# A vision-transformer layer with mixture of experts on one core: the first image's work ahead of the second's and of the expert weights

## Chip, core and metric

One core of a Trainium2 chip. The metric is the device time in microseconds of one execution of the whole kernel; three executions of the kernel before are given with their median, and one more was recorded by the hardware profiler.

## What is computed

Four images of 5x128x128 are cut into 256 patches of 320 numbers each. Cut to what matters:

```python
h = patches @ W_tok                                  # (4, 256, 256)
h = (h - mean) * rsqrt(var + eps) * gamma            # "u"
z = layernorm(h)
zn = layernorm(z) * ln_w + ln_b
q, k, v = split(zn @ W_qkv + b_qkv)                  # 16 heads of 16
h = h + z + softmax(q k^T / 4) v @ W_proj + b_proj   # "h1"
x2 = layernorm(h)
p = softmax(x2 @ router_w); top 2 of 8 experts
h = h + sum over the two: p_e * (gelu(x2 @ w_in[e] + b_in[e]) @ w_out[e] + b_out[e])
```

## The kernel before

Everything runs in one program with five hand-written instruction streams (blocks `sync`, `gpsimd`, `scalar`, `vector`, `tensor`); each engine runs its own in the order written, and semaphores join them. A unit of work is one image of 256 tokens. The loop `for t in range(B + 1)` does image t's attention and, beside it, the experts of image t-1; images 0 and 1 are started ahead of the loop, in the lines that the change reorders.

To keep float32 accuracy on TensorE, an operand is split in a high half (a copy to the type fp32r) and a low half (the operand less its high half), and a product is three matmuls. Weights are split too: the attention weights `wa_hi` (ScalarE), `wa_lo` (DVE); the expert weights `wi_hi`, `wo_hi` (ScalarE, one instruction of 128x4096 each) and `wi_lo`, `wo_lo` (POOL: `wi_low` in two halves of four experts, `wo_low` in one piece). `q` and `k` are kept as three bfloat16 pieces (`piece[0..2]`), which DMAs place into `q_st` and `k_st`, six slots each: 12 DMAs of 128 KB per image (`stack(b)` on SP; for image 0 three of them, `BY_SWDGE`, on POOL, line 385). Scores of a head are one product over these slots, and can begin when all twelve have landed.

The way of an image: `tok` (TensorE L1001), `first_norm` on DVE (moments L623, `variances` L657, `u` L663, and `variances` L668, which raises `s_var`), `norm_factors` on POOL (a power, L309), `second_norm` on DVE (`zn`, L631), `zn_transposes` (L1011), `znT_out` (ScalarE L436, L437), `zn_split` (DVE L687, L689), `qk_product` (L980), `qk_out` (ScalarE L448 and L452), `pieces` (DVE L697, L702, L704), the stacking DMAs (SP L263), `scores` (L1058) with `head_max` on DVE (L732) for each of 16 heads, `max_piece` (DVE L742, L746, L748, L750: four tiny operations for each half of the heads), `max_transposes` (L1074) and a small DMA of the maxima into `q_st`, then `scores_t` (L1090), the exponentials (ScalarE L480), `pv` (L1106), projection, second norm, router. `residual(b)` on POOL (L316, L318, L320, L324) forms the residual for the projection's result, and needs `rowp`, the broadcast rows gamma and the biases.

Tiles share space: `probs` lies in `stage_i`, where `w_in` was loaded, so the first exponential waits for `s_wilo` (all of `wi_low`); `oT`, `weighted`, `acc` and `g` lie in `stage_o`, where `w_out` was loaded, so `o_out(0)` waits for `s_wolo`.

Before the change, after `norm_factors(0)` and `residual(0)`, POOL does `wi_low` of experts 0 to 3, the three stacking DMAs, `norm_factors(1)`, `residual(1)`, `wi_low` of experts 4 to 7 and all of `wo_low`. In image 0's part of the loop the order on TensorE is: scores of heads 0 to 3, `zn_transposes(1)`, the other scores, then `scores_t` in pairs, with `max_transposes(0, 1)` after pair 1 and `qk_product(1, 0)` after pair 2.

Of the kernel before, what the change touches and what calls it, by code (L numbers as in the profile page):

```python
# [29 lines left out]
F32 = mybir.dt.float32  # L30
# [3 lines left out]
ALU = mybir.AluOpType  # L34
ACT = mybir.ActivationFunctionType
AX = mybir.AxisListType.X

P = 128
B, N, D, H, DH, E = 4, 256, 256, 16, 16, 8
# [15 lines left out]
def build(nc, xT, w_tok, w_attn, w_in, w_out, columns, row_params, b_out, out):  # L55
    with ExitStack() as ctx:
# [186 lines left out]
        @block.sync  # L243
        def _(sp):
            def load_x(b):

                if b >= 1:
                    sp.wait_ge(s_xlo, b)
                sp.dma_start(x_raw[:], xT[:, :, b * N:(b + 1) * N]).then_inc(d_x, 16)

            def stack(b):

                if b >= 1:
                    sp.wait_ge(s_ST, H * b)
                for i, (st, table) in enumerate(((q_st, Q_PIECE), (k_st, K_PIECE))):
                    for pc in range(3):
                        if pc == 0:
                            sp.wait_ge(s_p0, 2 * b + i + 1)
                        else:
                            sp.wait_ge((s_p1, s_p2)[pc - 1][i], b + 1)  # L260
                        for s in range(SLOTS):
                            if table[s] == pc and not (b == 0 and (i, s) in BY_SWDGE):
                                sp.dma_start(slot(st, s), piece[pc][:, two(i), :]).then_inc(d_stack, 16)  # L263

            def max_rows(b, hh):
                sp.wait_ge(s_mrow, 2 * b + hh + 1)

                sp.dma_start(q_st[MROW:KSC, hh * 8:hh * 8 + 8, :], m_row[:]).then_inc(d_m[hh], 16)

            load_x(0)  # L270
            sp.dma_start(stage_a[:], w_attn).then_inc(d_wa, 16)
            sp.dma_start(stage_i[:], w_in).then_inc(d_wi, 16)
            load_x(1)
            sp.wait_ge(s_wt, 1)
            sp.dma_start(wo_raw, w_out).then_inc(d_wo, 16)
            load_x(2)
            stack(0)
            for t in range(B + 1):
                if t < B:
                    for hh in range(2):  # L280
                        max_rows(t, hh)
                if t + 1 < B:
                    stack(t + 1)
                if t + 3 < B:
                    load_x(t + 3)
                if 1 <= t < B:
                    sp.wait_ge(s_acc, E * t)
                    sp.dma_start(out_v[t - 1], acc[(t - 1) % 2][:]).then_inc(d_out, 16)
            for tt in range(NT):
                sp.wait_ge(s_acc, E * B + tt)  # L290
                sp.dma_start(out_v[B - 1, :, tt, :], acc[(B - 1) % 2][:, tt, :]).then_inc(d_out, 16)
            sp.wait_ge(d_out, 16 * (B - 1 + NT))

        @block.gpsimd
        def _(pool):
# [8 lines left out]
            def norm_factors(b):  # L304

                pool.wait_ge(s_var, b + 1)
                if b >= 1:
                    pool.wait_ge(s_zn, b)
                pool.tensor_tensor(factors[:], variances[:], nhalf3[:], ALU.pow).then_inc(s_factors, 1)  # L309

            def residual(b):

                pool.wait_ge(s_factors, b + 1)
                if b >= 2:
                    pool.wait_ge(s_h1, b - 1)
                pool.tensor_tensor(r_sum[:], r_h0, r_z, ALU.add).then_inc(pool_own, 1)  # L316
                n_own[0] += 1
                link(pool.tensor_tensor(shift[:], mv_u[:, :, 0], r_z, ALU.mult))  # L318
                for tt in range(NT):
                    ins = pool.tensor_scalar(resid[b % 2][:, tt, :], u[:, tt, :], r_sum[:, tt:tt + 1], shift[:, tt:tt + 1],  # L320
                                             ALU.mult, ALU.subtract)
                link(ins)
                for tt in range(NT):
                    ins = pool.tensor_tensor(resid[b % 2][:, tt, :], resid[b % 2][:, tt, :], bp, ALU.add)  # L324
                ins.then_inc(s_resid, 1)
# [24 lines left out]
                    pool.wait_ge(s_acc, E * b + e)  # L350
                pool.tensor_tensor(acc[b % 2][:], weighted[:], acc[b % 2][:], ALU.add).then_inc(s_acc, 1)

            def wi_low(experts, last=False):

                ins = pool.tensor_tensor(wi_lo[:, experts], wi_raw[:, experts], wi_hi[:, experts].bitcast(F32), ALU.subtract)
                if last:
                    ins.then_inc(s_wilo, 1)

            def wo_low():

                pool.tensor_tensor(wo_lo[:], wo_raw, wo_hi[:].bitcast(F32), ALU.subtract).then_inc(s_wolo, 1)

            n_weighted = [0]
            pool.memset(nhalf[:], -0.5).then_inc(s_nhalf, 1)
# [6 lines left out]
            pool.wait_ge(s_ones, 2)  # L371

            norm_factors(0)
            pool.wait_ge(d_rowp, 16)
            residual(0)
            pool.wait_ge(s_wihi, 1)
            wi_low(slice(0, 4))
            for i, s in BY_SWDGE:

                pc = (Q_PIECE, K_PIECE)[i][s]  # L380
# [3 lines left out]
                    pool.wait_ge((s_p1, s_p2)[pc - 1][i], 1)  # L384
                pool.dma_start(slot((q_st, k_st)[i], s), piece[pc][:, two(i), :]).then_inc(d_stack_pool, 16)
            norm_factors(1)
            residual(1)
            wi_low(slice(4, E), last=True)
            pool.wait_ge(s_wohi, 1)
            wo_low()  # L390
            for t in range(B + 1):
                now, front, moe = t < B, 1 <= t < B - 1, t >= 1

# [27 lines left out]
        @block.scalar  # L421
        def _(act):
            act.dma_start(wt_raw, w_tok).then_inc(d_wt, 16)
            act.dma_start(cols[:], columns).then_inc(d_cols, 16)
            act.dma_start(rowp[:], row_params.partition_broadcast(P)).then_inc(d_rowp, 16)
            act.dma_start(bo[:], b_out).then_inc(d_bo, 16)

            def znT_out(b):

                act.wait_ge(s_znTp, b + 1)  # L430
                if b == 0:
                    act.wait_ge(d_cols, 16)
                if b >= 1:
                    act.wait_ge(s_znlo, b)
                    act.wait_ge(s_znhi, b)
                act.activation(znT[:, 0, :], half(ps_tok(b), 0), ACT.Identity, bias=lnb[:, 0:1], scale=lnw[:, 0:1])  # L436
                act.activation(znT[:, 1, :], half(ps_tok(b), 1), ACT.Identity, bias=lnb[:, 1:2],  # L437
                               scale=lnw[:, 1:2]).then_inc(s_znT, 1)

            def qk_out(b, i):  # L440


                act.wait_ge(s_qkp, 2 * b + i + 1)
                if b >= 1:
                    act.wait_ge(d_stack, stacked(b))
                    act.wait_ge(s_rem[i], b)
                for m in range(2):
                    last = act.activation(piece[0][:, 2 * i + m, :], half(ps_qk(b, i), m), ACT.Identity,  # L448
                                          bias=bqk[:, 2 * i + m:2 * i + m + 1])
                last.then_inc(s_p0, 1)  # L450
                for m in range(2):
                    last = act.activation(qk[:, 2 * i + m, :], half(ps_qk(b, i), m), ACT.Identity,  # L452
                                          bias=bqk[:, 2 * i + m:2 * i + m + 1])
                last.then_inc(s_qkf, 1)
# [86 lines left out]

            act.wait_ge(d_wa, 16)
            act.activation(wa_hi[:, :, 0:OR + E], wa_raw, ACT.Copy).then_inc(s_wahi, 1)
            act.wait_ge(d_wi, 16)
            act.activation(wi_hi[:], wi_raw, ACT.Copy).then_inc(s_wihi, 1)
            act.wait_ge(d_cols, 16)
            act.activation(ident_b[:], ident, ACT.Copy).then_inc(s_identb, 1)
            znT_out(0)
            act.wait_ge(d_wo, 16)
            act.activation(wo_hi[:], wo_raw, ACT.Copy).then_inc(s_wohi, 1)  # L550
            qk_out(0, 0)
            qk_out(0, 1)
            for t in range(B + 1):
                now, front, moe = t < B, 1 <= t < B - 1, t >= 1

# [56 lines left out]
        def _(dve):  # L612
# [22 lines left out]
            def split_x(b):  # L635
                dve.wait_ge(d_x, 16 * (b + 1))
                if b >= 1:
                    dve.wait_ge(s_tok, b)
                link(dve.tensor_copy(x_hi[:], x_raw[:]))
                dve.tensor_tensor(x_lo[:], x_raw[:], x_hi[:].bitcast(F32), ALU.subtract).then_inc(s_xlo, 1)  # L640
# [226 lines left out]

            first_norm(0, lambda: (wa_low(slice(0, OV), slice(0, 1)), wa_low(slice(0, OV), slice(1, 2))))
            second_norm(0)
            split_x(1)  # L870
            wa_low(slice(OV, OR + E), slice(0, NC))
            zn_split(0)
            first_norm(1)
            pieces(0, 0)
            pieces(0, 1)
            v_out(0)
            head_max(0, 0)
            head_max(0, 1)
            second_norm(1)
            for t in range(B + 1):  # L880
                now, front, moe = t < B, 1 <= t < B - 1, t >= 1

# [93 lines left out]
        def _(pe):  # L976
# [243 lines left out]

            tok(0)
            zn_transposes(0)
            tok(1)
            qk_product(0, 0)
            qk_product(0, 1)
            v_product(0)
            for t in range(B + 1):
                now, front, moe = t < B, 1 <= t < B - 1, t >= 1
# [189 lines left out]
```

## Time and profile before

| | |
|---|---|
| three executions | 289.75, 291.09, 291.34 us; median 291.09 |
| the profiled execution, own time | 290.44 us |
| its span in the trace | 288.4 us |
| busy: PE, DVE, ACT, POOL | 219.8, 170.5, 143.1, 103.5 us |
| TensorE weight loads (PEld) | 179.6 us |
| mean granted TensorE clock | 0.899 of full |
| DMA | 10237 packets, 15.18 MB, 53 GB/s in the mean |

The page cuts the span into 40 slices of 7.21 us; slice 0 is the first. The chain of waits is followed back from the last instruction, and names at each step what released it. In a timeline each line is a start, a duration, the engine, the source line, the operation with output and inputs, and in brackets the idle time before it with what ended it. Where x stands behind a row, the duration covers that many instructions.

### The profile page before, as it was taken

The page shows a single profiled execution, that of the slowest core. Times are in us where ns is not written, and L with a number is a line of the kernel's source. Part 1 is how long each engine was busy: PE and PEld are TensorE (multiplying, and loading weights), DVE is VectorE, ACT ScalarE, POOL GpSimd, SP SyncE. Part 2 cuts the span into 40 slices and gives each one's busy share as a digit, 9 for nine tenths or more (in the row PEclk, how much of TensorE's full clock was granted, in tenths as well). Part 3 has the DMA queues.
Part 4 walks back from the last instruction along what each step waited for, and adds up shares of the span by engine and source line. Part 5 has one row for each costly group of instructions (what it writes and reads, how often), then busy time and mean ns, then how long its engine had stood idle before and what let it go on. Part 6 is the DMA issues. An engine that isn't in the chain of part 4 may idle for free.

```text
span 288.4 us, 4596 instructions
## 1 busy us (share of the span) xinstructions
PE 219.8 (76%) x1696; PEld 179.6 (62%) x1696; DVE 170.5 (59%) x396; ACT 143.1 (50%) x275; POOL 103.5 (36%) x85
## 2 busy tenths in 40 slices
PE   1548011889744989999868988999859789969996
PEld 1448000346542869659857876599757655959995
DVE  4587719966734777436974774257759700665424
ACT  1268000154400556687565175786553868639362
POOL 6088999000000027173313350715206500333341
PEclk9999555558976699999997799999999999999999
DMA  7991960000493000000590100003911000001001
GB/s 238 396 333 35 137 66 1 2 2 2 87 124 59 0 4 0 4 1 2 117 103 2 36 5 2 0 2 65 140 17 39 3 2 2 0 2 36 3 0 36
DMA packets 10237, 15.18 MB, mean 53 GB/s; under 512 B 1040, under 2 KB 9496, under 8 KB 9832
## 3 DMA queue, kind: packets, MB, share of 16 engines
q1 hardware_dynamic: 9640, 13.68, 22.7%
q0 software_dynamic: 144, 0.39, 1.2%
q10 hardware_dynamic: 432, 0.83, 1.0%
q8 instruction: 13, 0.21, 0.3%
q14 instruction: 8, 0.07, 0.1%
HBM read 7.45 MB, written 1.05 MB: 29 GB/s over the span
## 4 chain that ended last, share of the span: by engine, by line
PE 53%; DVE 16%; DMA 14%; issue 6%; ACT 4%; SPq 4%; POOL 1%; ACTq 0%; POOLq 0%; DVEq 0%
PE bank L980 20%; DMA k_st<-piece 9%; PE bank L1211 8%; PE bank L1106 5%; PE bank L1090 5%; SPq L263 4%; PE bank L1058 4%; DMA rowp<-row_params_dram 4%; DVE neg_max L732 4%; PE bank L1217 4%; PE bank L1001 3%; DVE zn L631 3%; ACT stage_i L480 2%; PE bank L1172 1%; DVE variances L657 1%
## 5 line engine op out<-in xcount | busy, mean ns | idle before, releaser
L341 POOL TENSOR_TENSOR g_lo<-stage_o,g_hi 128x512 fp32r<-128x512 f32 x31 | 40.7, 1312 | 93.6 <-ACT g_hi L528 68.8
L732 DVE TENSOR_REDUCE neg_max<-bank 128x2 f32<-128x512 f32 x64 | 41.8, 684 | 24.1 <-PE bank L1058 23.8
L1058 PE MATMUL bank<-k_st,q_st 96*128 96x256 bf16 x128 | 25.9, 325 | 26.6 <-DMA k_st<-piece 23.4
L480 ACT ACTIVATE stage_i<-bank 128x512 f32<-128x512 f32 x64 | 34.6, 593 | 19.7 <-PE bank L1090 19.7
L980 PE MATMUL bank<-x2T_hi,wi_hi 128*128 128x256 f32 x128 | 39.1, 305 | 0.0
L980 PE MATMUL bank<-x2T_lo,wi_hi 128*128 128x256 f32 x128 | 37.2, 291 | 0.0
L980 PE MATMUL bank<-x2T_hi,wi_lo 128*128 128x256 f32 x128 | 37.1, 290 | 0.0
L522 ACT ACTIVATE stage_o<-bank,cols 128x256 f32<-128x256 f32 x64 | 26.8, 474 | 15.2 <-PE bank L980 14.8
L1058 PEld LDWEIGHTS bank<-k_st,q_st 96*128 96x128 bf16 x128 | 10.5, 107 | 37.2 <-DMA k_st<-piece 24.3
L1211 PE MATMUL bank<-wo_hi,g_hi 128*128 128x256 f32 x128 | 27.9, 300 | 0.4 <-DVE stage_o L762 0.4
L762 DVE SCALAR_TENSOR_TENSOR stage_o<-bank,gate,stage_o 128x256 f32<-128x256 f32 x46 | 20.1, 477 | 13.5 <-PE bank L1217 13.5
L1090 PE MATMUL bank<-q_st,k_st 99*128 99x256 bf16 x128 | 22.9, 293 | 5.3 <-ACT stage_i L480 3.8
L1211 PE MATMUL bank<-wo_lo,g_hi 128*128 128x256 f32 x128 | 26.0, 285 | 0.0
L1217 PE MATMUL bank<-wo_hi,g_lo 128*128 128x256 f32 x128 | 26.0, 285 | 0.0
L980 PEld LDWEIGHTS bank<-x2T_hi,wi_hi 128*128 128x128 f32 x128 | 25.4, 199 | 0.5
L980 PEld LDWEIGHTS bank<-x2T_hi,wi_lo 128*128 128x128 f32 x128 | 25.5, 199 | 0.0
L980 PEld LDWEIGHTS bank<-x2T_lo,wi_hi 128*128 128x128 f32 x128 | 25.3, 198 | 0.0
L528 ACT ACTIVATE g_hi<-stage_o 128x512 fp32r<-128x512 f32 x32 | 20.3, 634 | 4.1 <-PE bank L1217 3.2
L1211 PEld LDWEIGHTS bank<-wo_hi,g_hi 128*128 128x128 f32 x128 | 20.0, 193 | 2.8 <-issue 2.4
L1211 PEld LDWEIGHTS bank<-wo_lo,g_hi 128*128 128x128 f32 x128 | 20.1, 193 | 0.0
L1217 PEld LDWEIGHTS bank<-wo_hi,g_lo 128*128 128x128 f32 x128 | 20.1, 193 | 0.0
L1090 PEld LDWEIGHTS bank<-q_st,k_st 99*128 99x128 bf16 x128 | 9.4, 101 | 17.0 <-ACT stage_i L480 12.4
(137 smaller groups left out, 449.4 us busy)
## 6 DMA issues: line engine op xcount, KB each, us to landing
q_st<-piece SPq DMA_DIRECT2D x24, 128.0 KB, 3.7
k_st<-piece SPq DMA_DIRECT2D x21, 128.0 KB, 5.9
stage_i<-w_in_dram SPq DMA_DIRECT2D x1, 2048.0 KB, 14.0
stage_o<-w_out_dram SPq DMA_DIRECT2D x1, 2048.0 KB, 14.1
x_raw<-xT_dram SPq DMA_DIRECT2D x4, 336.0 KB, 6.0
stage_a<-w_attn_dram SPq DMA_DIRECT2D x1, 1032.0 KB, 8.6
out_dram<-stage_o SPq DMA_DIRECT2D x3, 256.0 KB, 2.2
rowp<-row_params_dram ACTq DMA_DIRECT2D x1, 384.0 KB, 11.1
```

Of the source, the lines that this page charges most:

```text
L341: pool.tensor_tensor(g_lo[e % 2][:], g[e % 2][:], g_hi[e % 2][:].bitcast(F32), ALU.subtract).then_inc(s_glo, 1)
L480: act.activation(probs[:, h % (2 * G), :, :], both(ps_t[h % 2]), ACT.Exp, scale=SCALE).then_inc(s_exp, 1)
L522: last = act.activation(g[e % 2][:, hc, :], half(ps_hidden(b, e), hc), ACT.Gelu_apprx_tanh, bias=bin_[:, e, hc:hc + 1])
L528: act.activation(g_hi[e % 2][:], g[e % 2][:], ACT.Copy).then_inc(s_ghi, 1)
L732: dve.tensor_reduce(neg_max[:, :, h], both(ps_s[h % 2]), AX, ALU.max, negate=True).then_inc(s_max, 1)
L762: ins = dve.scalar_tensor_tensor(out=a[:, tt, :], in0=half(ps_expert(b, e), tt), scalar=gate[b % 2][:, tt, e:e + 1], in1=a[:, tt, :], op0= ...
L980: mm = pe.matmul(o, w, x, start=(i == 0), stop=(i == len(pairs) - 1))
L1058: mm = pe.matmul(half(ps_s[h % 2], tt), q_st[0:MROW, h, tt * P:(tt + 1) * P], k_st[0:MROW, h, :], start=True, stop=True)
L1090: mm = pe.matmul(half(ps_t[h % 2], tt), k_st[0:KSC, h, tt * P:(tt + 1) * P], q_st[0:KSC, h, :], start=True, stop=True)
L1106: mm = pe.matmul(ps_pv(b, gr // 2)[32 * j:32 * j + 32, (gr % 2) * N:(gr % 2 + 1) * N], v_aug[:, tt, h, :], probs[:, h % (2 * G), tt, :], s ...
L1211: pe.matmul(o, g_hi[e % 2][:, hc, t_], w[:, e, hc, :], start=(i == 0), stop=False)
L1217: mm = pe.matmul(o, g_lo[e % 2][:, hc, t_], wo_hi[:, e, hc, :], start=False, stop=(hc == NC - 1))
```

## The change

Nothing is computed otherwise. The diff moves and cuts instructions at the head of each engine's stream:

- SP issues the second image's load ahead of that of `w_in`; the former waits until the first image is split (`s_xlo`), and so now does the latter.
- ScalarE's queue loads `rowp` ahead of `cols`; ScalarE does `znT_out(0)` and both `qk_out(0, .)` ahead of `ident_b`, `wi_hi` and `wo_hi`.
- POOL waits for `s_znlo` of image 0 ahead of `residual(0)`, does the three stacking DMAs and `norm_factors(1)` next, then `wi_low` in eight instructions, `residual(1)`, and `wo_low` in eight.
- DVE does the last part of `wa_low` and `zn_split(0)` ahead of `split_x(1)`, `pieces(0, .)` ahead of `first_norm(1)`, and `second_norm(1)` ahead of the first two `head_max`.
- TensorE does `qk_product(0, .)` ahead of `tok(1)`.

```diff
             load_x(0)
             sp.dma_start(stage_a[:], w_attn).then_inc(d_wa, 16)
+            load_x(1)
             sp.dma_start(stage_i[:], w_in).then_inc(d_wi, 16)
-            load_x(1)
             sp.wait_ge(s_wt, 1)
...
-            def wi_low(experts, last=False):
+            def wi_low(e):
-                ins = pool.tensor_tensor(wi_lo[:, experts], wi_raw[:, experts], wi_hi[:, experts].bitcast(F32), ALU.subtract)
-                if last:
+                ins = pool.tensor_tensor(wi_lo[:, e], wi_raw[:, e], wi_hi[:, e].bitcast(F32), ALU.subtract)
+                if e == E - 1:
                     ins.then_inc(s_wilo, 1)
-            def wo_low():
-                pool.tensor_tensor(wo_lo[:], wo_raw, wo_hi[:].bitcast(F32), ALU.subtract).then_inc(s_wolo, 1)
+            def wo_low(e):
+                ins = pool.tensor_tensor(wo_lo[:, e], wo_raw[:, e], wo_hi[:, e].bitcast(F32), ALU.subtract)
+                if e == E - 1:
+                    ins.then_inc(s_wolo, 1)
...
             norm_factors(0)
+            pool.wait_ge(s_znlo, 1)
             pool.wait_ge(d_rowp, 16)
             residual(0)
-            pool.wait_ge(s_wihi, 1)
-            wi_low(slice(0, 4))
             for i, s in BY_SWDGE:
...
             norm_factors(1)
+            pool.wait_ge(s_wihi, 1)
+            for e in range(E):
+                wi_low(e)
             residual(1)
-            wi_low(slice(4, E), last=True)
             pool.wait_ge(s_wohi, 1)
-            wo_low()
+            for e in range(E):
+                wo_low(e)
...
             act.dma_start(wt_raw, w_tok).then_inc(d_wt, 16)
+            act.dma_start(rowp[:], row_params.partition_broadcast(P)).then_inc(d_rowp, 16)
             act.dma_start(cols[:], columns).then_inc(d_cols, 16)
-            act.dma_start(rowp[:], row_params.partition_broadcast(P)).then_inc(d_rowp, 16)
...
             act.activation(wa_hi[:, :, 0:OR + E], wa_raw, ACT.Copy).then_inc(s_wahi, 1)
+            znT_out(0)
+            qk_out(0, 0)
+            qk_out(0, 1)
+            act.activation(ident_b[:], ident, ACT.Copy).then_inc(s_identb, 1)
             act.wait_ge(d_wi, 16)
             act.activation(wi_hi[:], wi_raw, ACT.Copy).then_inc(s_wihi, 1)
-            act.wait_ge(d_cols, 16)
-            act.activation(ident_b[:], ident, ACT.Copy).then_inc(s_identb, 1)
-            znT_out(0)
             act.wait_ge(d_wo, 16)
             act.activation(wo_hi[:], wo_raw, ACT.Copy).then_inc(s_wohi, 1)
-            qk_out(0, 0)
-            qk_out(0, 1)
...
             second_norm(0)
-            split_x(1)
             wa_low(slice(OV, OR + E), slice(0, NC))
             zn_split(0)
-            first_norm(1)
+            split_x(1)
             pieces(0, 0)
             pieces(0, 1)
+            first_norm(1)
             v_out(0)
+            second_norm(1)
             head_max(0, 0)
             head_max(0, 1)
-            second_norm(1)
...
             zn_transposes(0)
-            tok(1)
             qk_product(0, 0)
             qk_product(0, 1)
+            tok(1)
             v_product(0)
```

## Rows read from the trace of the kernel before

**Rows 1.** The page's 40 slices: busy tenths, granted clock, DMA share.

```profile
PE   1548011889744989999868988999859789969996
PEclk9999555558976699999997799999999999999999
DMA  7991960000493000000590100003911000001001
```

**Rows 2.** The chain that ended last, 24 to 73 us: start, duration, what.

```profile
24.64 3.30 DVE variances L657
...
29.83 0.17 DVE variances L668
...
34.54 6.95 DMA k_st<-piece
...
43.47 7.09 DVE zn L631 x2
...
57.08 0.09 DVE m_piece L750
...
64.01 2.56 PE bank L980 x12
...
69.11 1.43 PE bank L980 x12
```

**Rows 3.** Timeline of POOL, 0 to 110 us.

```profile
17.82 3.79 POOL L320 TENSOR_SCALAR resid<-u,r_sum,shift 128x256 f32<-128x256 f32 x2
...
23.31 4.62 POOL L355 TENSOR_TENSOR wi_lo<-stage_i,wi_hi 128x2048 fp32r<-128x2048 f32 x1
...
30.64 1.38 POOL L309 TENSOR_TENSOR factors<-variances,nhalf 128x6 f32<-128x6 f32 x1
32.11 0.53 POOL L316 TENSOR_TENSOR r_sum<-factors 128x2 f32<-128x2 f32 x1
...
36.83 4.49 POOL L355 TENSOR_TENSOR wi_lo<-stage_i,wi_hi 128x2048 fp32r<-128x2048 f32 x1
41.28 8.80 POOL L361 TENSOR_TENSOR wo_lo<-stage_o,wo_hi 128x4096 fp32r<-128x4096 f32 x1
```

**Rows 4.** Timelines of DVE, then POOL, 223 to 234 us.

```profile
228.06 0.91 DVE L742 CAST m_piece<-neg_max 128x16 bf16<-128x16 f32 x1
229.00 1.19 DVE L746 TENSOR_TENSOR m_rem<-neg_max,m_piece 128x16 f32<-128x16 f32 x1
230.22 0.17 DVE L748 CAST m_piece<-m_rem 128x16 bf16<-128x16 f32 x1
...
227.64 1.29 POOL L351 TENSOR_TENSOR stage_o<-stage_o 128x512 f32<-128x512 f32 x1
228.88 1.28 POOL L341 TENSOR_TENSOR g_lo<-stage_o,g_hi 128x512 fp32r<-128x512 f32 x1
```

**Rows 5.** Timeline of all engines, 0 to 62 us.

```profile
12.76 0.88 DVE L663 SCALAR_TENSOR_TENSOR u<-bank,mv_t,rowp 128x256 f32<-128x256 f32 x2 [0.54 <-DMA rowp<-row_params_dram]
...
19.29 1.23 DVE L645 TENSOR_TENSOR wa_lo<-stage_a,wa_hi 128x1040 fp32r<-128x1040 f32 x1
...
23.57 0.76 DVE L623 BATCH_NORM_STATS2 stats<-bank 128x6 f32<-128x256 f32 x2 [1.50 <-PE bank L1001]
...
26.22 0.82 ACT L448 ACTIVATE piece<-bank,cols 128x256 bf16<-128x256 f32 x2
...
27.07 6.04 SPq L263 DMA_DIRECT2D q_st<-piece  x6
...
33.11 0.93 DVE L704 TENSOR_TENSOR piece<-stage_a,piece 128x512 bf16<-128x512 f32 x1
```

**Rows 6.** Timeline, 54 to 76 us.

```profile
60.90 0.17 DVE L742 CAST m_piece<-neg_max 128x16 bf16<-128x16 f32 x1
...
62.07 0.69 DVE L689 TENSOR_TENSOR znT_lo<-znT,znT_hi 128x512 fp32r<-128x512 f32 x1
...
63.66 0.56 PE L980 MATMUL bank<-znT_hi,wa_hi 128*128 128x256 f32 x1
```

## Prediction

> **What bounds the kernel now.** I read the page's slices first [rows 1], then the chain of work that ended last between 12 and 62 us, then POOL's and DVE's timelines over the same time. From slice 13 (94 us) on TensorE is busy for eight or nine tenths of nearly every slice and the diff touches nothing there; an edit of the first images can only move that part as a block. What is to be gained lies before it. The slices show it: TensorE's granted clock is at its lower level (1.2 GHz) in slices 5 to 8 (36 to 65 us), and TensorE itself does next to nothing in slices 4 to 6. The chain names three pieces there [rows 2]: a DVE operation on 128x2 numbers that takes 3.30 us (`variances`, L657), the last stacking DMA (6.95 us from issue to landing at 41.49), and `zn` of the second image (L631), 7.09 us for two operations on 128x256 numbers. POOL's timeline has the cause beside them [rows 3]: `wi_low` runs 23.31 to 27.93 as L657 waits, and `wo_low`, one instruction of 8.80 us, runs 41.28 to 50.08; `zn` ends 0.4 us after it. So DVE is shut out while POOL is inside one long instruction. The same pair of rows late in the kernel gives the rule by which I price the change [rows 4]: a `m_piece` cast of 0.17 us issued at 228.06 ends at 228.97, where POOL's L351 ends (228.93); POOL's next instruction then runs 228.88 to 230.16, and the DVE subtraction issued at 229.00 ends at 230.19; with POOL idle the next takes 0.17. A DVE operation that needs what POOL holds waits for the end of the POOL instruction under way, and POOL takes it back in between. The reductions of PSUM (`head_max`) I take to be free of it.
>
> The Trainium skill, "SBUF — State Buffer", section "Who interferes with whom", says the same as an exclusive lock on a port pair: a cast, a copy or a `tensor_scalar`, or any DVE operation with two SBUF inputs against a GpSimd operation that reads SBUF, is blocked whole. Row for row the casts and the subtractions of [rows 4] agree; two subtractions beside POOL's `tensor_scalar` of L320 do not wait so long [rows 5]. By the rule alone the gain would be the 2.7 us summed below; by those rows up to 3.7 more, the first rival.
>
> **The change, part by part.** All is counted against the profiled execution: span 288.4, its own time 290.44, so 2.04 us around the span; the median of the three runs is 291.09.
>
> *Loads.* `rowp` is no longer behind the 2 MB of expert weights: its wait of 0.54 us before `u` goes [rows 5], and the first chain of image 0 is that much earlier. The weights, issued some 6 us later and as large as before, are due at about 17 and 23 us, and are first read at 27 and 31 us: no cost.
>
> *First image first.* `zn` ends at 17.1, its transposes at 18.3; ScalarE now takes `znT` at once (1.0 us) instead of behind `wi_hi`, DVE splits it in 1.1, and `qk_product(0,0)` starts at 20.6, where before it began behind `tok(1)`, whose results DVE had at 23.57 [rows 5]. It pays for that in clock: twelve such matmuls took 2.56 us at the lower level and 1.43 at the upper [rows 2]. Before, `tok(1)` warmed the clock for it within 3.8 us; so I take 18 of the 24 at 0.213 and 6 at 0.12: half 0 ends at 23.3, half 1 at 25.2. ScalarE, which was inside `wo_hi` until just before 26.22 [rows 5], forms `piece0` in 0.82 and the first stacking DMA is issued at 24.15 instead of 27.07 [rows 5]. The twelve stacking DMAs are served one after another (DMA share 9 and 6 tenths in slices 4 and 5 [rows 1]) and landed 14.42 us after the first issue (34.54 + 6.95 - 27.07 [rows 2, 5]): now at 38.6, 2.9 us sooner. The three that POOL issues come at 27.0 to 28.8, since `residual(0)` (L316 to L324, some 6 us, of which 3.79 in L320 [rows 3]) is now held until 20.5; the queue has work until 29.3, so it does not run dry. With pieces delayed by up to 4 us it still would not.
>
> *Second image.* DVE does `pieces(0,·)` from 24.95, 3.7 us plus about 1.1 of waits on `residual(0)`, to 29.8. `first_norm(1)` follows: 6.6 us before (23.57 to 30.19 [rows 5, 2]), less 3.1 of stall as POOL has nothing left to run, 3.5: `s_var` at 33.3. POOL's power took 1.38 [rows 3], and a little more in image 0: 34.9. `second_norm(1)` now stands ahead of `head_max`; even with two waits of 1.24 it ends at 38.2, before the landing. So the 7.1 us behind `head_max(0,1)` go [rows 2]. If nothing came in their place, the heads from h=2 on would be 2.9 + 7.1 = 10.0 us sooner, less some 0.5 for the four transposes that lay beside the stall: 9.5.
>
> *What comes in their place.* The low halves wait now behind `norm_factors(1)`, so POOL stands idle from 28.8 to 33.3, and then has all of them at once: 8 `wi_low`, `residual(1)`, 8 `wo_low`. A 128x512 subtraction or addition of POOL starts 1.24 us after the one before it [rows 4]; pro rata of 8.80 for 4096 it would be 1.10. `residual(1)` lasted 32.11 to 36.83, 4.7 [rows 3]. So from 34.9: `wi_low` until 45.3 (9.9, and 0.4 lost to `zn`), `residual(1)` until 50.0, `wo_low` 9.9 and about 0.4 lost to a cast: **60.3**, where POOL was done at 50.08 before. `s_wilo` at 45.3 is ahead of the first exponential (53), `s_wolo` ahead of `o_out(0)` (73): neither delays anything. But DVE has ten port operations inside that time. The first four (`max_piece(0,0)`) fall, from 45.4, beside POOL's small operations and L320: I put 1.3 us on them together (0.3 to 2.4), so the last head ends at 52.7, 8.2 sooner than 60.90 [rows 6]. The other six stand one behind another: L742, L746, L748, L750, L687, L689, which lasted 60.90 to 62.76 [rows 6]. Now each waits for one `wo_low`: ends at 53.7, 55.0, 56.2, 57.5, 59.1, and the last at 60.9. TensorE stands in its order behind them (`max_transposes(0,1)`, then `qk_product(1,0)`, which needs both halves of `znT`): it started at 63.66 [rows 6] and starts now at 61.0. From there everything hangs on TensorE's and ScalarE's own order as before: the last `scores_t` at 73.9, `stack(1)`, its 15 us of DMA, the heads of image 1. The clock rose 4.0 us after 63.66 and should again. The shift of 2.7 stays to the end.
>
> Sum: 290.44 - 2.7 = 287.7; the first four waits and the start of the POOL run each have about 1 us of play, and the pace of 1.10 instead of 1.24 would give 1.3 more gain (POOL done at 58.2). I take 2.8: **287.6**, which is 1.2% under the median of before. If POOL were out of the way entirely it would be 9.5.
>
> The bound from both sides of an unknown: a port operation met by a POOL instruction costs at least 0.24 us (L704, 0.93 [rows 5] against 0.69 for the same shape in [rows 6]) and at most 1.24, its whole length; I take the upper for the six, since their opponent is the kind of [rows 4], and the lower for those beside L320.
>
> **The rivals.**
> (a) *DVE mostly slips in.* L645 at 19.29, issued as POOL's second L320 had just begun, took 1.23 for 1040 columns, unhindered, and POOL lost the time instead (3.79 for the pair) [rows 3, 5]. If the three subtractions among the six do so too, 3.7 us of waits are saved: gain 5 to 6, 285; if casts as well, up to 9.5, 281. Against: [rows 4] show a subtraction blocked for all of a POOL subtraction. Chance 0.20.
> (b) *The forecast minus its margin: no change.* The run on POOL starts 1.5 us later than I say (lower clock in `qk_product(0,·)`, `pieces` held by `residual(0)`); each microsecond there goes through to `wo_low`'s end and to TensorE at 61.0. Gain 0 to 1.4: 289 to 290.4. Chance 0.17.
> (c) *Slower.* Between two POOL instructions with no semaphore between them DVE does not get in; then eight instructions block as one. `zn` of image 1 waits out all `wi_low` (34.9 + 9.9 = 44.8), the heads start at 45.6 instead of 38.6, the first `max_piece` comes at 51.8 and waits out `wo_low` to 60.0; L750 of the first half ends at 62.3 instead of 57.16 [rows 2], 5.2 later: 295.6. It decides as soon as the first `max_piece` falls inside `wo_low`. For: in [rows 4] both instructions had semaphores to look at. Against: L645 got between the two L320, which have none. Chance 0.13.
>
> **How the numbers follow.** The forecast (gain 1.5 to 5) has 0.50. A measurement of this kernel can tell about 0.5%, 1.45 us, from no change; the three runs of before spread over 1.6 us. Faster: 0.50 + 0.20 = 0.70; same 0.17; slower 0.13. For 8 in 10 the range leaves out the best end of (a) and all of (c): 282.0 to 290.8.
>
> **What would show it.** In the changed profile: first stacking DMA at 24 and landing at 38 to 39; L657 and `zn` of image 1 never above 1.7 us; 16 POOL subtractions of 1.24 us with no DVE gap, the last ending near 60; the four `m_piece` operations of the second half about 1.2 us apart; `qk_product(1,0)` at 61. The forecast is wrong if the six operations keep their 0.2 us steps (then (a)), if `zn` takes over 4 us (then (c)), or if a new wait appears behind 73 us.

## Result and profile after

The changed kernel takes 287.86 us in the median of 20 runs (286.44 to 294.83), the kernel before 291.05 in 20 runs beside them. The ratio is **0.9926, interval 0.9902 to 0.9949**: 1.5 to 2.9 us faster, 2.15 in the middle; the medians are 3.2 apart, as they count every run, and the ratio leaves out those more than 1.5% above the fastest of their kernel. 287.6 was forecast, as a gain of 2.8.

| | before | after |
|---|---|---|
| median | 291.05 | 287.86 |
| profiled execution, own time | 290.44 | 290.25 |
| its span | 288.4 | 288.1 |
| busy DVE, POOL | 170.5, 103.5 | 168.7, 104.0 |

The profiled execution of the changed kernel is one of its slower ones, 2.4 us above its median; a part of that is traced below. The slices of the page, to be laid beside [rows 1]: TensorE's hole of slices 4 to 6 (0, 1 and 1 tenths) has become the shorter one of slices 4 and 5 (3 and 1), slices 7 and 8 are at 6 tenths where they were at 8, and the clock still stands at its lower level from slice 5 to 8.

```profile
PE   0618318669735999999859988999769789969996
...
PEclk9999855558965699999997799999999999999999
DMA  7694960000592000000680100002921000001001
```

POOL's timeline answers to [rows 3]. There is now one run from 36.42 to 60.44 us, eight `wi_lo`, the residual, eight `wo_lo`, at 1.24 us an instruction, where before POOL was done at 50.08:

```profile
35.07 1.36 POOL L309 TENSOR_TENSOR factors<-variances,nhalf 128x6 f32<-128x6 f32 x1 [4.54 <-DVE variances L671]
36.42 9.91 POOL L355 TENSOR_TENSOR wi_lo<-stage_i,wi_hi 128x512 fp32r<-128x512 f32 x8
...
46.74 2.44 POOL L320 TENSOR_SCALAR resid<-u,r_sum,shift 128x256 f32<-128x256 f32 x2
49.26 1.41 POOL L324 TENSOR_TENSOR resid<-resid,rowp 128x256 f32<-128x256 f32 x2
50.63 9.81 POOL L361 TENSOR_TENSOR wo_lo<-stage_o,wo_hi 128x512 fp32r<-128x512 f32 x8
```

DVE's timeline answers to [rows 6] and to `zn` in [rows 2]. The long `zn` is down to 2.63 us and lies before the heads. In its place the six small operations behind the last head, 0.17 to 0.69 us each when free, take 54.44 to 61.45 instead of 60.90 to 62.76. The first five wait; the sixth, issued at 60.76, comes after POOL's last subtraction (60.44) and takes its free 0.69:

```profile
36.47 2.63 DVE L634 TENSOR_SCALAR zn<-u,mv_u,factors 128x256 f32<-128x256 f32 x2 [0.78 <-POOL factors L309]
...
48.29 0.25 DVE L745 CAST m_piece<-neg_max 128x16 bf16<-128x16 f32 x1
...
54.44 1.15 DVE L745 CAST m_piece<-neg_max 128x16 bf16<-128x16 f32 x1
55.62 1.19 DVE L749 TENSOR_TENSOR m_rem<-neg_max,m_piece 128x16 f32<-128x16 f32 x1
56.85 1.18 DVE L751 CAST m_piece<-m_rem 128x16 bf16<-128x16 f32 x1
58.06 1.19 DVE L753 TENSOR_TENSOR m_piece<-m_rem,m_piece 128x16 bf16<-128x16 f32 x1
59.17 1.55 DVE L690 CAST znT_hi<-znT 128x512 fp32r<-128x512 f32 x1
60.76 0.69 DVE L692 TENSOR_TENSOR znT_lo<-znT,znT_hi 128x512 fp32r<-128x512 f32 x1
```

TensorE waits for them twice, 3.06 us and 0.94 us, and `qk_product(1,0)` starts at 61.60 (before 63.66). From the timeline of all engines, 40 to 76 us:

```profile
59.31 0.39 PE L1077 MATMUL bank<-ident_b,m_piece 128*24 128x128 bf16 x2 [3.06 <-DVE m_piece L753]
...
61.60 0.55 PE L983 MATMUL bank<-znT_hi,wa_hi 128*128 128x256 f32 x1 [0.94 <-DVE znT_lo L692]
```

One thing at the very start was not forecast. DVE's timeline again, first lines: it waits 2.20 us for the first image, and casts it at 7.75, where it did so at 5.48 before without a wait.

```profile
4.34 1.22 DVE L861 CAST wt_hi<-stage_o 112x768 fp32r<-112x768 f32 x1 [4.34 <-DMA stage_o<-w_tok_dram]
7.75 0.56 DVE L863 CAST x_hi<-x_raw 112x768 fp32r<-112x768 f32 x1 [2.20 <-DMA x_raw<-xT_dram]
```

So there were three questions for the chip: is the first image late because of the change, are the waits of DVE on POOL what keeps the gain small, and how much of it is the order's and how much the cut's.

### The profile page after: what moved, and what is told of

Its sections match the earlier page's. It is cut to its first block, busy times and chain, and to the rows that moved or that the text cites. A ratio compares the mean times of both kernels' runs of the same rounds, so it can differ in the third digit from the quotient of the medians.

```text
span 288.1 us, 4609 instructions
## 1 busy us (share of the span) xinstructions
PE 220.6 (77%) x1696; PEld 179.5 (62%) x1696; DVE 168.7 (59%) x396; ACT 143.4 (50%) x275; POOL 104.0 (36%) x98
## 4 chain that ended last, share of the span: by engine, by line
PE 54%; DVE 15%; DMA 12%; issue 6%; ACT 5%; SPq 4%; POOL 1%; ACTq 0%; DVEq 0%; POOLq 0%
PE bank L983 21%; DMA k_st<-piece 10%; PE bank L1214 8%; PE bank L1109 5%; PE bank L1061 5%; DVE neg_max L735 5%; SPq L263 4%; PE bank L1220 4%; PE bank L1093 4%; PE bank L1004 3%; DMA x_raw<-xT_dram 2%; ACT stage_i L484 2%; DVE m_rem L749 2%; PE bank L1175 1%; DVE m_piece L745 1%
## 5 line engine op out<-in xcount | busy, mean ns | idle before, releaser
L983 PEld LDWEIGHTS bank<-x2T_lo,wi_hi 128*128 128x128 f32 x128 | 25.4, 199 | 0.0
L983 PEld LDWEIGHTS bank<-x2T_hi,wi_lo 128*128 128x128 f32 x128 | 25.4, 198 | 0.0
```

Of the source, the lines that this page charges most:

```text
L983: mm = pe.matmul(o, w, x, start=(i == 0), stop=(i == len(pairs) - 1))
```

## Experiments

In all tables of the following, the mark is the issue of the first stacking DMA of image 1 in the profile (`stack(1)`, which follows the last `scores_t` of image 0). It stood at 73.92 us before and at 72.68 in the changed kernel; behind it all kernels here run the same code. The medians come from four series, in which the kernel before had 291.05, 292.05, 291.18 and 290.21; less than 1 us between kernels of different series is not read here. Each kernel has one profile, the mark too is from that one execution.

### The changed kernel again

No edit.

> The changed kernel as it is, a second look and the control of this series. Theory LOAD: in the changed kernel the first image lands late (x_hi at 7.75 us, 5.48 before) because the broadcast load of rowp now stands ahead of cols in ScalarE's queue and takes the DMA engines; then it is so in this profile too. Rival CHANCE: the landing varies from run to run, and x_hi starts near 5.5 here. Theory PORT: whatever the start, POOL's sixteen low-half instructions run back to back for about 9.9 + 9.8 us and the four second m_piece operations are about 1.2 us apart. Time 287 to 289 against 291 before.

288.35 us (6 runs), ratio 0.989 (0.9833 to 0.9947), mark at 72.60. The first image is late again, x_hi at 8.38, and POOL's run is the same 9.90 and 9.99 us. The first of the four second `m_piece` operations takes 0.60, the other three are 1.2 apart, and here both halves of `znT` wait too (1.55 and 1.64). PORT fits. The second late landing speaks against CHANCE and fits LOAD, but does not yet show which edit delays it.

### `cols` ahead of `rowp` again

```diff
-            act.dma_start(rowp[:], row_params.partition_broadcast(P)).then_inc(d_rowp, 16)
             act.dma_start(cols[:], columns).then_inc(d_cols, 16)
+            act.dma_start(rowp[:], row_params.partition_broadcast(P)).then_inc(d_rowp, 16)
```

> The changed kernel with one edit: cols is loaded ahead of rowp again. LOAD: x_hi starts near 5.5 instead of 7.75; u may wait up to 0.5 us for rowp; the start of POOL's run of low halves comes 1.7 to 2.2 us earlier (34.2 to 34.7 instead of 36.42) and so does qk_product(1,0): 285.7 to 286.5. CHANCE: no difference beyond 1 us, 287 to 288.5.

**285.63 us**, ratio 0.9791 (0.974 to 0.9843), 2.7 us under the changed kernel of the same series; mark at 69.29. `x_hi` starts without a wait, `u` did not wait for `rowp` at all, and POOL's run starts at 34.30, 2.1 us earlier than in the first profile of the change, as does `qk_product(1,0)` (59.48 against 61.60). The mark is 3.4 earlier; the other 1.3 lie behind the start of `qk_product(1,0)` and are the clock's (taken up with the clock further down). Two rows of DVE:

```profile
5.63 0.56 DVE L863 CAST x_hi<-x_raw 112x768 fp32r<-112x768 f32 x1
...
12.30 0.87 DVE L666 SCALAR_TENSOR_TENSOR u<-bank,mv_t,rowp 128x256 f32<-128x256 f32 x2
```

That one line of the change costs about as much as the whole change brings (2.7 us here, against 2.15 by the ratio above and 3.2 by that of this series).

### `rowp` held until the first image is there

```diff
-            act.dma_start(rowp[:], row_params.partition_broadcast(P)).then_inc(d_rowp, 16)
             act.dma_start(cols[:], columns).then_inc(d_cols, 16)
             act.dma_start(bo[:], b_out).then_inc(d_bo, 16)
+            act.wait_ge(d_x, 16)
+            act.dma_start(rowp[:], row_params.partition_broadcast(P)).then_inc(d_rowp, 16)
```

> The changed kernel with rowp's load issued last and only after the first image has landed. If rowp's broadcast ahead of the first image is what delayed it (7.2 to 8.4 us in the three kernels that issue it second, 5.5 to 6.1 in those that issue it third), x_hi starts at 5.5 to 5.7; rowp, issued near 5.5, must land by 12.3 to cost nothing, and if so the time is that of the kernel with cols first, 285 to 286. Rival (the later load of w_in or plain variation): x_hi again above 7, 287.5 or more.

286.57 us (285.81 to 290.88), ratio 0.9879 (0.9837 to 0.9921); `x_hi` at 5.50, `u` at 12.17 with no wait for `rowp`, mark at 69.31, 0.02 from that of `cols` first:

```profile
5.50 0.56 DVE L864 CAST x_hi<-x_raw 112x768 fp32r<-112x768 f32 x1
```

The median is 0.6 above the expected band, and the interval of the ratio overlaps that of the changed kernel run again, so these six runs alone would not tell the two apart. The landing does, and settles the cause of the delay: `x_hi` starts at 5.48 to 6.10 in all seven profiles of this study with `rowp` issued behind `cols`, and at 7.18 to 8.54 in all five with it ahead. The kernel before the change and the one with `cols` first and `w_in` late agree, so the later load of `w_in` is not it.

### The cut alone

On the kernel before, `wi_low` and `wo_low` in one instruction per expert, in the old places:

```diff
-            wi_low(slice(0, 4))
+            for e in range(4):
+                wi_low(e)
...
-            wi_low(slice(4, E), last=True)
+            for e in range(4, E):
+                wi_low(e)
             pool.wait_ge(s_wohi, 1)
-            wo_low()
+            for e in range(E):
+                wo_low(e)
```

> The kernel before with one edit: wi_low and wo_low one instruction per expert, in the old order. Theory PORT: L657's 3.30 us fall to at most 1.3, zn of image 1 from 7.1 us to 2 to 2.6, and POOL's run ends near 52 to 53 instead of 50.1, so that only the first max_piece group meets it (up to 2 us lost): gain 3 to 5.5 us, 286 to 288, as much as the whole change gave or more. Rival ORDER (the gain comes from the order, the cut alone does little): gain under 1.5 us, 289.5 to 291.5.

**286.14 us**, ratio 0.981 (0.9759 to 0.986), mark at 71.06. L657's 3.30 us are 0.19, `zn` takes 1.67, the run of `wo_low` ends at 53.0 and so only the first `m_piece` group meets it; the second has its 0.17 us:

```profile
26.23 0.19 DVE L662 TENSOR_SCALAR variances<-mv_t 128x2 f32<-128x2 f32 x1
...
45.31 1.67 DVE L636 TENSOR_SCALAR zn<-u,mv_u,factors 128x256 f32<-128x256 f32 x2
...
51.34 0.47 DVE L747 CAST m_piece<-neg_max 128x16 bf16<-128x16 f32 x1
...
58.13 0.17 DVE L747 CAST m_piece<-neg_max 128x16 bf16<-128x16 f32 x1
```

The cut without any of the reordering is faster than the whole change by 2.2 us in the medians of one series (its first image is not late: `x_hi` at 6.10).

### The order alone

The changed kernel with `wi_low` in two instructions and `wo_low` in one:

```diff
-            for e in range(E):
-                wi_low(e)
+            wi_low(slice(0, 4))
+            wi_low(slice(4, E), last=True)
...
-            for e in range(E):
-                wo_low(e)
+            wo_low()
```

> The changed kernel without the cut: wi_low in two instructions, wo_low in one, everything else in the new order. PORT: zn of image 1, issued as POOL starts its run at 36 to 37, waits 4.5 us or more (done at 41 to 46), and the first max_piece group, or the second, falls inside the 8.8 us of wo_low (about 50 to 59): the exponentials start some 5 us later than in the whole change or qk_product(1,0) at 64 or later: 290 to 296. Rival (the order is what gives, the cut only smooths): 287.5 to 289.

**292.68 us** (12 runs), ratio 1.0087 (1.0048 to 1.0125): slower than before, though less than 2%. Mark at 77.66. Each of the two `zn` waits out one half of `wi_low`, together 9.10 us and past the landing of the stack, and the first `m_piece` waits out the rest of `wo_low`; both DVE rows end within 0.2 us of POOL's (45.93, 59.08):

```profile
36.98 9.10 DVE L631 TENSOR_SCALAR zn<-u,mv_u,factors 128x256 f32<-128x256 f32 x2 [0.78 <-POOL factors L309]
...
51.98 7.13 DVE L742 CAST m_piece<-neg_max 128x16 bf16<-128x16 f32 x1
```

```profile
36.94 8.99 POOL L355 TENSOR_TENSOR wi_lo<-stage_i,wi_hi 128x2048 fp32r<-128x2048 f32 x2
...
50.28 8.80 POOL L361 TENSOR_TENSOR wo_lo<-stage_o,wo_hi 128x4096 fp32r<-128x4096 f32 x1
```

### `wo_low` in sixteen instructions

```diff
-                ins = pool.tensor_tensor(wo_lo[:, e], wo_raw[:, e], wo_hi[:, e].bitcast(F32), ALU.subtract)
+                for c in range(NC):
+                    ins = pool.tensor_tensor(wo_lo[:, e, c], wo_raw[:, e, c], wo_hi[:, e, c].bitcast(F32), ALU.subtract)
```

> The changed kernel with wo_low in sixteen instructions of 128x256 instead of eight. PORT: a wait is what is left of the POOL instruction under way, so each of the six is about 0.7 us instead of 1.2 (m_piece operations 0.7 to 0.8 apart), though POOL's run grows from 9.8 to some 11.2 us: both halves of znT near 59 to 59.5 instead of 61.45, 286 to 287. Rival (each change of hands has a fixed price of about 1.2 us): the same 1.2 us steps, 288 or more.

286.74 us, ratio 0.9866 (0.9818 to 0.9914), mark at 69.46, though the first image was late in this profile too. The steps are 0.69 us, with POOL's run longer (11.61 us instead of 9.81):

```profile
55.17 0.65 DVE L750 TENSOR_TENSOR m_rem<-neg_max,m_piece 128x16 f32<-128x16 f32 x1
55.86 0.65 DVE L752 CAST m_piece<-m_rem 128x16 bf16<-128x16 f32 x1
56.54 0.65 DVE L754 TENSOR_TENSOR m_piece<-m_rem,m_piece 128x16 bf16<-128x16 f32 x1
```

The wait has the length of the POOL instruction in the way; it is not a price per change of hands.

### `wo_low` late

The changed kernel, with POOL held back until DVE has split image 1:

```diff
-            residual(1)
+            pool.wait_ge(s_znlo, 2)
             pool.wait_ge(s_wohi, 1)
             for e in range(E):
                 wo_low(e)
+            residual(1)
```

> The changed kernel with POOL's wo_low held until zn_split(1) is done (s_znlo), and residual(1) behind it. PORT: the four second m_piece operations keep their 0.2 us and the split takes 1.1, so that both halves of znT of image 1 are ready near 55.5 instead of 61.45, and qk_product(1,0), behind its place in TensorE's order, starts near 57 instead of 61.60; wo_low then meets pieces(1,.) (1 to 2 us of waits there) and ends near 67, ahead of o_out(0): 283 to 285. Rival (the six waits were hidden behind TensorE's own order or the exponentials): gain under 1 us on the changed kernel, 286.5 to 288.5.

**283.68 us**, ratio 0.9714 (0.966 to 0.9769), 4.7 us under the changed kernel; mark at 66.70, 5.9 earlier. The same six operations take 1.9 us:

```profile
53.59 0.17 DVE L746 CAST m_piece<-neg_max 128x16 bf16<-128x16 f32 x1
53.80 0.18 DVE L750 TENSOR_TENSOR m_rem<-neg_max,m_piece 128x16 f32<-128x16 f32 x1
54.01 0.17 DVE L752 CAST m_piece<-m_rem 128x16 bf16<-128x16 f32 x1
54.22 0.17 DVE L754 TENSOR_TENSOR m_piece<-m_rem,m_piece 128x16 bf16<-128x16 f32 x1
54.31 0.42 DVE L691 CAST znT_hi<-znT 128x512 fp32r<-128x512 f32 x1
54.77 0.69 DVE L693 TENSOR_TENSOR znT_lo<-znT,znT_hi 128x512 fp32r<-128x512 f32 x1
```

The edit moves `residual(1)` behind `wo_low` too. `wo_low` now stands beside `pieces(1,0)`, whose three operations take 1.2 to 1.7 us each there, and itself lasts 10.99 us instead of 9.81: DVE's turns of this size cost POOL time.

### Both edits, and the old order with the late `wo_low`

The diffs of `cols` first and of the late `wo_low` together on the changed kernel; and the late `wo_low` on the kernel with the cut alone.

> Both edits together on the changed kernel: cols loaded ahead of rowp, and POOL's wo_low held until zn_split(1), residual(1) behind it. If the late first image and the six waits are separate losses they add: 288.35 - 2.7 (the first alone) - 4.7 (the second alone) = 281 us, 280.3 to 282. If one hides the other (the DMA of the stack, or the exponentials, ends last once the waits are gone): 282.5 to 283.7.

**279.94 us**, ratio 0.9642 (0.9595 to 0.9688), mark at 63.90. The two losses are separate and add: 2.7 + 4.7 expected, 8.4 measured between medians of two series, with the median 0.4 below the expected band; by the ratios, which each refer to the kernel before in their own series, it is 8.0 expected and 7.2 measured.

> The kernel before with the cut by expert and wo_low held until zn_split(1), residual(1) behind it, but none of the reordering. Theory PORT alone: zn of image 1 takes 0.7 us behind the first two head_max, no m_piece waits: 282.5 to 284. What it is above e5 is the worth of the order itself once POOL is out of the way: 1.5 to 3 us are expected, from the first stacking DMA 2.5 to 4 us earlier less the clock it costs. Rival (the order brings nothing): within 1 us of e5.

284.52 us, ratio 0.9782 (0.9733 to 0.9831), mark at 67.23. That is 0.5 above the expected band. With POOL out of the way and `cols` first, the order is worth 4.6 us in the medians, 3.7 between the profiled executions and 3.3 by the marks, more than I expected; with `wo_low` in its early place it was 0.5 (286.14 for the cut alone, 285.63 for `cols` first). The profiles show where most of it is, `cols` first with the late `wo_low` ahead of the old order here: the heads begin 2.4 us later, and `zn` (0.73 us) is again behind the first two of them.

```profile
39.15 1.04 PE L1062 MATMUL bank<-k_st,q_st 96*128 96x256 bf16 x4 [9.59 <-DMA k_st<-piece]
```

```profile
41.53 1.04 PE L1064 MATMUL bank<-k_st,q_st 96*128 96x256 bf16 x4 [13.81 <-DMA k_st<-piece]
```

### Both edits, sixteen instructions

The kernel of 279.94 us with `wo_low` in sixteen.

> The fastest kernel so far (279.9: cols first, wo_low late) with wo_low in sixteen instructions. wo_low then stands beside pieces(1,0), whose three operations waited about 0.9 us each; they would wait 0.4. If those waits lie on the way to the second stack the gain is up to 1 us (279 to 280), if they are hidden behind the scores_t of image 0 it is none, and the longer run (11.6 us) may hold o_out(0): 280 to 281.5.

280.27 us, ratio 0.967 (0.9633 to 0.9708), mark at 64.36. The waits of `pieces(1,0)` shrink but a few of `pieces(1,1)` appear, as the run is longer (12.78 us); no gain. That these waits were hidden behind the `scores_t` of image 0 fits, but one run of six does not show it.

| kernel | median us | ratio | mark us |
|---|---|---|---|
| before | 291.05 | 1 | 73.92 |
| order alone | 292.68 | 1.0087 | 77.66 |
| the change | 287.86 | 0.9926 | 72.68 |
| `wo_low` in 16 | 286.74 | 0.9866 | 69.46 |
| `rowp` held | 286.57 | 0.9879 | 69.31 |
| cut alone | 286.14 | 0.981 | 71.06 |
| `cols` first | 285.63 | 0.9791 | 69.29 |
| cut, late, old order | 284.52 | 0.9782 | 67.23 |
| late | 283.68 | 0.9714 | 66.70 |
| both, in 16 | 280.27 | 0.967 | 64.36 |
| **both** | **279.94** | **0.9642** | 63.90 |

From the mark to the end of the program the profiled spans hold 213.9 us (both edits), 214.3 (cut alone), 214.4 (`cols` first) and 214.5 (before), but 215.4 in the profile of the change. It loses 0.5 us against before up to the first stacking DMA of image 2 (63.49 against 62.94) and 0.7 from there to the first row of maxima of that image (31.66 against 30.94). That second stretch took 29.47 with `cols` first. By the view of busy times, the change first, then `cols` first (columns as in the first line):

```profile
core 0: us, PE busy (x) PEld busy (x) DVE busy (x) ACT busy (x) POOL busy (x), PEclk, DMA share, GB/s
136.17:167.83 31.66, 26.43 (x185) 23.46 (x185) 22.26 (x56) 14.12 (x32) 9.21 (x7) 0.89 0.37 59
```

```profile
132.25:161.72 29.47, 24.70 (x185) 22.26 (x185) 21.80 (x56) 14.03 (x32) 9.17 (x7) 0.94 0.40 63
```

The same 185 matmuls ran at a granted clock of 0.89 in the one and 0.94 in the other; an image later the kernel with `cols` first gave most of it back (58.45 us from these maxima to the next image's, against 56.85). So the change's profile, 0.3 us of span under that of before, shows less than the runs do; of the 2.4 us between it and its median this accounts for about one. Another 0.7 to 1.3 us lie ahead of the mark, behind `qk_product(1,0)`, as shown further down; the rest was not traced.

## Why the prediction was right, and where it was not

The time was right (287.86 against 287.6, inside the range, faster as forecast), and so was the mechanism. But several of its steps failed or were mis-sized by 1 to 2 us, in both directions, so that the closeness of the number is in part luck. The number also mixes two references: 287.6 takes 2.8 from the one profiled execution (290.44), not from the median (291.05), and the gain measured by the ratio is 2.15. In the profile of the change the mark came only 1.24 us earlier, where the forecast's shift of 2.7 would have put it at 71.2 (the 73.9 that it names for the last `scores_t` is the time of before).

- *What bounds the kernel.* Right. With POOL's long instructions cut, and nothing else, 4.9 us go (286.14 against 291.05; 5.5 by the ratio of its own series).
- *Loads, "no cost".* Wrong, and the largest miss. I counted what `rowp` gains by going first (0.54 us) and what the weights lose (nothing), but not what the first image, issued on another queue at 0.73 us, loses to it: 2.3 us at `x_hi` in the profile, 2.1 at `qk_product(1,0)` and 2.7 in the median by the experiment. Then the 0.5 us it was to save are saved by `cols` first as well, where `w_in` is issued later too. The weights landed at 20.8 and 25.6, not at 17 and 23, and still cost nothing: they are first read at 29.20 and 32.72, without a wait.
- *First image first.* Nearly right in length, shifted by the above: the first stacking DMA at 26.65, 2.5 later than forecast, and 15.0 us from there to the landing at 41.60 against 14.4. The clock cost came nearly as counted: sixteen of the 24 matmuls at about 0.21 us each instead of 18, with half 0 in 2.92 us by the chain against 2.7.
- *Second image.* Nearly right: the pieces took 4.1 us instead of the 4.8 counted, POOL's run starts at 36.42: the pieces began 2.5 us late (27.45), took 0.7 less, and the norm with POOL's power 0.3 less, which makes 34.9 + 1.5. `zn` 2.63 us, hidden.
- *POOL's run.* Its pace was right, 1.24 us each, and its end too (60.44, forecast 60.3), but by two misses: it began 1.5 us late and lasted 24.0 us instead of 25.4, as DVE's turns within it, on small operands, cost POOL next to nothing and the residual took 4.3.
- *The waits.* The six: the first five end within 0.2 us of the forecast steps, but the sixth did not wait (0.7 us after the fifth, 1.8 forecast), since the last head ended 1.7 us later than forecast and POOL's run was over by then; together 7.0 us against 8.2. The run in sixteen pieces (0.69 us steps) and the late one (0.2 us steps) show that the length of the POOL instruction is what is paid. By the Trainium skill, "SBUF — State Buffer", section "Who interferes with whom", casts and two-input subtractions are blocked alike; the five rows that met a POOL subtraction agree. The first four: mis-sized, about 0.2 us together against 1.3, as they fell on the gaps and on L320: the cast at 48.29 lies inside POOL's second L320 and took 0.25 us, where the rest of that instruction was 0.9. These two gave back part of what the late image took.
- *"The clock rose 4.0 us after 63.66 and should again."* Wrong by about 1 us: in the change's profile it is at 0.50 from 61.60 to 64.60 and at 0.54 in the three microseconds after, where before it was at 0.83 in the second three. `pv` of the first group takes 1.86 us in the chain instead of 1.11, and of the 2.06 us at `qk_product(1,0)` only 1.24 are left at the mark. It is not the stand-still of 3.06 us just before that does it: with `cols` first TensorE stood still for 3.04, and the clock was at 0.50 in the three microseconds from 59.48 and at 1.00 in the next three. The same code from the start of `qk_product(1,0)` to the mark took 11.1 us in this profile and 10.4 in the second one of the same kernel, and 9.8, 10.1 and 10.0 with `cols` first, in sixteen and with `rowp` held. So up to 1.3 us of a difference between marks is when the clock rose in that execution, and what decides it was not found. The change first, then before:

```profile
61.60:64.60 3.00, 3.00 (x14) 2.84 (x15) 0.06 (x1) 0.00 (x0) 0.00 (x0) 0.50 0.01 2
64.60:67.60 3.00, 3.00 (x24) 1.17 (x23) 2.84 (x7) 1.09 (x2) 0.00 (x0) 0.54 0.00 0
```

```profile
66.66:69.66 3.00, 3.00 (x31) 1.83 (x30) 2.84 (x7) 1.82 (x4) 0.00 (x0) 0.83 0.00 0
```

- *The rivals.* (a) fell: each of the first five waited out a POOL instruction. (b) was close: the start of the run was in fact 1.5 us late, as it says, and the shorter run made up for it. (c) fell as put: DVE does get in between POOL instructions that have no semaphore between them (`zn` took two turns among the eight `wi_lo`). Where the instructions are not cut, in the order alone, its steps come nearly as it lists them (heads at 46.0, first `max_piece` at 51.98, waiting until 59.1), and the kernel is slower than before, by 1.6 us in the medians and 2.5 by the ratio instead of 5.2.
- *"Out of the way entirely it would be 9.5."* The kernel with both edits is 11 us under before in the medians, and 10.5 between the profiled executions. By the profiles the last head ends 9.1 us sooner, near the 9.5; the mark is 10.0 sooner, as the clock between them is higher (the first twelve matmuls of `qk_product(1,0)` take 2.21 us instead of 2.56, `scores_t` behind them 0.45 instead of 0.88), and about 0.6 lies behind the mark.

## What to carry over

Moving work to an engine that shares something with the critical one is priced by the other's single instructions: every DVE cast or subtraction that met a POOL subtraction here paid what was left of the instruction under way, so cut the long ones and, better, put them where the critical engine has nothing of that kind to do; here the placing was worth 4.7 us in the new order and 1.6 in the old one by the medians (5.9 and 3.8 at the marks), the cut 4.9. A reordering that frees the first chain also pushes background work later, and one must look at which chain that work then runs beside. When a small load is moved ahead, count the loads on the other queues that land later for it, the first one above all.

## What was not expected of the hardware

- The broadcast load of `rowp` (384 KB written, 3 KB read) issued at 1.15 us delays the landing of a 336 KB load issued before it, at 0.73 on another queue, by 2.3 us, from under 5.5 to 7.7 (5.5 to 6.1 and 7.2 to 8.5 over twelve profiles); issued 0.47 us later, behind `cols`, it does not. Why was not tried.
- A DVE operation that waits for POOL gets the very next turn even when POOL's next instruction has nothing to wait for: five or six in a row, 1.2 us apart, and 0.69 apart with instructions of half the size.
- Beside POOL's `TENSOR_SCALAR` L320 (1.2 us each) the `m_piece` cast is not held to its end: 0.25, 0.32 and 0.39 us in the profiles of the change, of `cols` first and of `rowp` held, 0.17 when free.
- TensorE's clock differed between profiles in code that no edit touched (0.89 or 0.94 over the same 185 matmuls, 2.2 us), most of it given back an image later; the stretch behind `qk_product(1,0)` differed by up to 1.3 us in the same way. One profile alone can't size a change of 1%.
